# Attention and routed experts: rests of b1 folded into b2, and a new order of the first products

**Trace summary.** One profiled execution on the slowest core, in us unless ns is written; L12 is line 12 of the kernel. 1 busy time (PEld: TensorE's weight loads), 2 busy tenths in 40 slices (PEclk: granted clock), 3 DMA queues, 4 the chain that ended last, 5 costly groups with the idle time before them and its releaser, 6 DMA issues.

```text
span 82.5 us, 1306 instructions
## 1 busy us (share of the span) xinstructions
PE 77.5 (94%) x443; PEld 62.4 (76%) x443; DVE 58.8 (71%) x186; ACT 35.6 (43%) x76; POOL 21.2 (26%) x28
## 2 busy tenths in 40 slices
PE   5969999999999999999999999999999999999950
PEld 5957877866897669759877678769877688599940
DVE  0098997999899879963899769806994099169040
ACT  6016498818900496609002695336004861190000
POOL 2042528238920650060002530320003300600000
PEclk9999999999999999999999999999999999999999
DMA  1879991000000000030000000030000000300003
GB/s 31 271 254 373 397 407 83 0 4 8 0 0 0 0 0 0 0 127 12 0 0 0 0 0 0 0 127 0 0 4 8 0 0 0 127 0 0 0 0 127
DMA packets 1446, 4.87 MB, mean 59 GB/s; under 512 B 160, under 2 KB 416, under 8 KB 1312
## 3 DMA queue, kind: packets, MB, share of 16 engines
q1 hardware_dynamic: 1296, 4.34, 14.1%
q10 hardware_dynamic: 144, 0.45, 1.8%
HBM read 3.75 MB, written 1.05 MB: 58 GB/s over the span
## 4 chain that ended last, share of the span: by engine, by line
PE 88%; DMA 4%; DVE 3%; DVEq 1%; issue 0%
PE ps_hid L672 8%; PE ps_hid L674 8%; PE ps_hid L673 8%; PE ps_y L729 8%; PE ps_y L731 7%; PE ps_y L730 7%; PE ps_hid L702 4%; DMA first_in<-in_first 4%; PE ps_b L782 3%; PE ps_a L782 3%; PE ps_b L820 2%; PE ps_t L834 2%; PE ps_a L816 2%; PE ps_t L831 2%; PE ps_t L763 2%; PE ps_hid L691 1%
## 5 line engine op out<-in xcount | busy, mean ns | idle before, releaser
L450 DVE SCALAR_TENSOR_TENSOR hid_lo<-ps_hid,unit_rest,hid_hi 128x512 fp32r<-128x512 f32 x32 | 22.5, 744 | 11.1 <-ACT hid_hi L366 11.1
L366 ACT ACTIVATE hid_hi<-ps_hid 128x512 fp32r<-128x512 f32 x32 | 16.5, 609 | 6.3 <-PE ps_hid L702 6.3
L672 PE MATMUL ps_hid<-xT_hi,w_hi 128*128 128x512 f32 x28 | 11.5, 411 | 0.0
L674 PE MATMUL ps_hid<-xT_hi,w_lo 128*128 128x512 f32 x28 | 11.1, 395 | 0.0
L673 PE MATMUL ps_hid<-xT_lo,w_hi 128*128 128x512 f32 x28 | 11.0, 394 | 0.0
L729 PE MATMUL ps_y<-hid_hi,w_hi 128*128 128x512 f32 x24 | 10.3, 429 | 0.0
L731 PE MATMUL ps_y<-hid_lo,w_hi 128*128 128x512 f32 x24 | 9.5, 396 | 0.0
L730 PE MATMUL ps_y<-hid_hi,w_lo 128*128 128x512 f32 x24 | 9.5, 394 | 0.0
L318 POOL TENSOR_TENSOR sc_lo<-sc,sc_hi 128x512 fp32r<-128x512 f32 x4 | 5.2, 1290 | 13.9 <-ACT sc_hi L393 13.9
L388 ACT ACTIVATE route<-ps_t 128x512 fp32r<-128x512 f32 x3 | 1.8, 600 | 14.3 <-PE ps_t L794 14.3
L295 POOL TENSOR_TENSOR rstd<-var_eps,minus_half 128x4 f32<-128x4 f32 x3 | 3.0, 1011 | 14.3 <-DVE var_eps L465 14.3
(11 more groups left out here) (147 smaller groups left out, 165.6 us busy)
## 6 DMA issues: line engine op xcount, KB each, us to landing
x_byT<-in_xT SPq DMA_DIRECT2D x1, 1024.0 KB, 10.2
later<-in_later SPq DMA_DIRECT2D x1, 896.0 KB, 8.0
weights<-in_weights SPq DMA_DIRECT2D x1, 768.0 KB, 6.2
outT_d<-outT SPq DMA_DIRECT2D x3, 256.0 KB, 2.3
first_in<-in_first SPq DMA_DIRECT2D x1, 529.5 KB, 3.2
second<-in_second ACTq DMA_DIRECT2D x1, 440.5 KB, 4.1
outT_d<-outT SPq DMA_DIRECT2D x2, 128.0 KB, 1.9
```

The lines of the kernel that those rows point to most:

```text
L366: act.activation(hid_hi[:, b, :], hid_bank(k), ACT.Relu).then_inc(hid_hi_ready, 1)
L450: dve.scalar_tensor_tensor(hid_lo[:, b, :], hid_bank(k), unit_rest[:, b, 0:1].bitcast(F32), hid_hi[:, b, :].bitcast(F32), ALU.max, ALU.sub ...
L672: pe.matmul(acc, w1_hi[:, w], cols(xT_hi, g), start=True, stop=False)
L674: pe.matmul(acc, w1_lo[:, w], cols(xT_hi, g), start=False, stop=False)
```

**Starting point.**

| what | value |
| --- | --- |
| time, median of 3 runs | 84.36 us (84.33 to 84.36) |
| the profiled execution's own time | 84.31 us |
| its span in the profile | 82.5 us |
| TensorE products (PE) busy | 77.5 us, 94% of the span |
| VectorE (DVE) busy | 58.8 us, 71% |
| ScalarE (ACT) busy | 35.6 us, 43% |
| GpSimd (POOL) busy | 21.2 us, 26% |
| share of PE in the chain that ended last | 88% |

**Reference program.**

```python
xn = layernorm(x)
q, k, v = split(xn @ W_qkv.T + b_qkv)
att = (einsum('bqd,bkd->bqk', q, k) / sqrt(128) * M) @ v      # M: 0.99 ** (i - j) where i >= j, no softmax
idx = argmax(xn @ router_w.T + router_b)                      # one of 32 experts for each token
def expert(w1, b1, w2, b2):                                   # 128 -> 32 -> 128
    return relu(relu(xn @ w1 + b1) @ w2 + b2)
out = x + att + expert[idx](xn)
```

**Modification.**

- The constant "rests of b1 times w2" is now computed with the rests as the loaded operand, repeated in 64 columns, and w2 as the moving one, so that it comes out along a row, once on each of b2's 64 rows. It is subtracted from b2 once, and the reduced b2 is rounded and split again. The combinations use a plain 0.0 for their maximum, and the addition of attention loses its extra operand.
- In the head, the first products of the lead are done by halves of 256 columns: first pair of row products, first half of the lead, second pair, second half. ScalarE rounds the first w1 before it takes x's first half out of PSUM, and takes the second half too, which VectorE did.
- The transfer of the weights is cut in two: the rest of w1, then w2. A set-up product goes to another bank.

```diff
-        unit_rest = sb("unit_rest", [P, NB, 2], F32R)
-        rest_out = sb("rest_out", [P, 1])
-        rest_back = sb("rest_back", [P, 1])
+        unit_rest = sb("unit_rest", [P, NB, BR], F32R)
+        b2_less = sb("b2_less", [BR, D])
...
-        set_up, set_up_late = ps_hid[QUAD - 1], ps_hid[QUAD - 2]
+        set_up, set_up_late = ps_hid[QUAD - 1], ps_b
...
-            sp.dma_start(weights[:], weights_d).then_inc(weights_in, 16)
+            sp.dma_start(weights[:, 0:W1_REST], weights_d[:, 0:W1_REST]).then_inc(w1_rest_in, 16)
+            sp.dma_start(weights[:, W1_REST:], weights_d[:, W1_REST:]).then_inc(w2_in, 16)
...
(ScalarE)
+            act.wait_ge(second_landed, 16)
+            w1_early, w1_rest = slice(0, W1_ENDS[0] * P), slice(W1_ENDS[0] * P, E * H)
+            act.activation(w1_hi[:, w1_early], w1_cols(w1_early), ACT.Copy).then_inc(w1_hi_ready, 1)
             act.wait_ge(xT_mm, 1)
             act.activation(xT[0][:, 0:HT, :], xk_first[0], ACT.Copy).then_inc(xT_ready, 1)
             act.activation(xT_hi[:, first(0)], xk_first[0], ACT.Copy).then_inc(xT_hi_ready, 1)
-            act.wait_ge(second_landed, 16)
-            w1_early, w1_rest = slice(0, W1_ENDS[0] * P), slice(W1_ENDS[0] * P, E * H)
-            act.activation(w1_hi[:, w1_early], w1_cols(w1_early), ACT.Copy).then_inc(w1_hi_ready, 1)
-            act.wait_ge(xT_late_ready, 1)
-            act.activation(xT_hi[:, first(1)], xk_first[1], ACT.Copy).then_inc(xT_hi_ready, 1)
             act.wait_ge(setup_mm, 2)
             act.activation(lean_b[:], set_up_late[:, 0:1], ACT.Copy).then_inc(rowb_ready, 1)
+            act.wait_ge(xT_mm, 2)
+            act.activation(xT[0][:, HT:, :], xk_first[1], ACT.Copy).then_inc(xT_late_ready, 1)
+            act.activation(xT_hi[:, first(1)], xk_first[1], ACT.Copy).then_inc(xT_hi_ready, 1)
...
-                    act.wait_ge(rest_mm, 1)
-                    act.activation(rest_out[:], ps_t[:, 0:1], ACT.Copy).then_inc(rest_ready, 1)
-                    act.activation(rest_back[:], ps_t[:, 0:1], ACT.Copy, scale=-1.0).then_inc(rest_ready, 1)
+                    act.wait_ge(rest_ready, 1)
+                    act.activation(b2_parts[0:BR, :], b2_less[:], ACT.Copy).then_inc(b2_hi_ready, 1)
...
(VectorE)
-                dve.scalar_tensor_tensor(cols(attT, n), ps_t[:], rest_back[:], cols(x_byT, n), ALU.add,
-                                         ALU.add).then_inc(att_ready, 1)
+                dve.tensor_tensor(cols(attT, n), ps_t[:], cols(x_byT, n), ALU.add).then_inc(att_ready, 1)
...
-                dve.scalar_tensor_tensor(cols(outT, g), ps_y[:], rest_out[:], cols(attT, g), ALU.max,
+                dve.scalar_tensor_tensor(cols(outT, g), ps_y[:], 0.0, cols(attT, g), ALU.max,
...
-            dve.wait_ge(xT_mm, 2)
-            dve.tensor_copy(xT[0][:, HT:, :], xk_first[1]).then_inc(xT_late_ready, 1)
...
-            dve.wait_ge(b2_hi_ready, 1)
-            low = slice(E, BR)
-            dve.tensor_tensor(b2_parts[low, :], second[low, L_B2:L_B1], b2_parts[low, :].bitcast(F32),
-                              ALU.subtract).then_inc(b2_ready, 1)
...
             hidden_lo(0, 2)
             hidden_lo(0, 3)
+            dve.wait_ge(rest_mm, 1)
+            dve.tensor_tensor(b2_less[:], second[0:BR, L_B2:L_B1], ps_t[0:BR, 0:D], ALU.subtract).then_inc(rest_ready, 1)
             norm_apply(1)
+            dve.wait_ge(b2_hi_ready, 2)
+            low = slice(E, BR)
+            dve.tensor_tensor(b2_parts[low, :], b2_less[low, :], b2_parts[low, :].bitcast(F32),
+                              ALU.subtract).then_inc(b2_ready, 1)
...
(TensorE)
+            def lead_high(h):
+                wait(pe, xT_hi_ready, h + 1)
+                if h == 0:
+                    wait(pe, g_lo_ready, 1)
+                for acc, w in lead:
+                    pe.matmul(acc[:, first(h)], w1_hi[:, w], xT_hi[:, first(h)], start=h == 0, stop=False)
...
             def lead_hidden():
-                wait(pe, rowb_ready, 1)
-                wait(pe, g_lo_ready, 1)
-                for acc, w in lead:
-                    pe.matmul(acc, w1_hi[:, w], cols(xT_hi, 0), start=True, stop=False)
                 key_products(0)
...
-                    part = pe.matmul(ps_t[:, 0:2], w2_hi[:, b * D:(b + 1) * D], unit_rest[:, b, :],
+                    part = pe.matmul(ps_t[0:BR, 0:D], unit_rest[:, b, :], w2_hi[:, b * D:(b + 1) * D],
                                      start=b == 0, stop=b == NB - 1)
...
             def transpose_x(n):
-                if n == 1:
-                    wait(pe, rest_ready, 2)
...
-            pe.wait_ge(roww_ready, 1)
-            row_products(0)
+            first_rows(0)
+            lead_high(0)
+            first_rows(1)
+            lead_high(1)
             lead_hidden()
```

More of the change, by code:

```diff
@@ L39 @@
 HT = NT // 2
+W1_REST = (NB - QUAD) * P
 W1_ENDS = (QUAD, QUAD + 2, NB)
@@ L106, in build @@
         second = sb("second", [P, L_W])
-        weights = sb("weights", [P, (NB - QUAD) * P + NB * D])
+        weights = sb("weights", [P, W1_REST + NB * D])
         later = sb("later", [P, SEQ + TOK - GT])
@@ L182, in build @@
         first_landed, later_in, xT_in = [sem(name) for name in ("first_landed", "later_in", "xT_in")]
-        second_landed, weights_in = [sem(name) for name in ("second_landed", "weights_in")]
+        second_landed, w1_rest_in, w2_in = [sem(name) for name in ("second_landed", "w1_rest_in", "w2_in")]
         out_stored = sem("out_stored")
@@ L233, in w2_cols @@
         def w2_cols(w):
-            return weights[:, (NB - QUAD) * P + w.start:(NB - QUAD) * P + w.stop]
+            return weights[:, W1_REST + w.start:W1_REST + w.stop]
         def half(t, h):
@@ L417, in _ @@
             act.activation(b2_parts[:], second[:, L_B2:L_B1], ACT.Copy).then_inc(b2_hi_ready, 1)
-            act.wait_ge(weights_in, 16)
+            act.wait_ge(w1_rest_in, 16)
             act.activation(w1_hi[:, w1_rest], w1_cols(w1_rest), ACT.Copy).then_inc(w1_hi_ready, 1)
@@ L422, in _ @@
             evacuate_route(0)
+            act.wait_ge(w2_in, 16)
             w2_early, w2_late = slice(0, W2_ENDS[0] * D), slice(W2_ENDS[0] * D, NB * D)
@@ L563, in add_attention @@
                 wait(dve, att_mm, n + 1)
-                wait(dve, rest_ready, 2)
-                dve.scalar_tensor_tensor(cols(attT, n), ps_t[:], rest_back[:], cols(x_byT, n), ALU.add,
-                                         ALU.add).then_inc(att_ready, 1)
+                dve.tensor_tensor(cols(attT, n), ps_t[:], cols(x_byT, n), ALU.add).then_inc(att_ready, 1)
             def combine(g):
@@ L577, in combine_half @@
                 wait(dve, half_mm, h + 1)
-                dve.scalar_tensor_tensor(half(outT, h), last_y(h), rest_out[:], half(attT, h), ALU.max,
+                dve.scalar_tensor_tensor(half(outT, h), last_y(h), 0.0, half(attT, h), ALU.max,
                                          ALU.add).then_inc(half_ready, 1)
@@ L604, in _ @@
             build_gate()
-            dve.tensor_tensor(unit_rest[:], unit_hi[:].bitcast(F32).unsqueeze(2).broadcast_to([P, NB, 2]),
-                              second[:, L_UNIT:L_W].unsqueeze(2).broadcast_to([P, NB, 2]),
+            dve.tensor_tensor(unit_rest[:], unit_hi[:].bitcast(F32).unsqueeze(2).broadcast_to([P, NB, BR]),
+                              second[:, L_UNIT:L_W].unsqueeze(2).broadcast_to([P, NB, BR]),
                               ALU.subtract).then_inc(unit_ready, 1)
-            dve.wait_ge(b2_hi_ready, 1)
-            low = slice(E, BR)
-            dve.tensor_tensor(b2_parts[low, :], second[low, L_B2:L_B1], b2_parts[low, :].bitcast(F32),
-                              ALU.subtract).then_inc(b2_ready, 1)
             dve.wait_ge(rowb_ready, 1)
@@ L674, in hidden @@
                 pe.matmul(acc, w1_lo[:, w], cols(xT_hi, g), start=False, stop=False)
-            def lead_hidden():
-                lead = [(ps_hid[b][:], slice(b * P, (b + 1) * P)) for b in range(QUAD)]
-                wait(pe, rowb_ready, 1)
-                wait(pe, g_lo_ready, 1)
-                for acc, w in lead:
-                    pe.matmul(acc, w1_hi[:, w], cols(xT_hi, 0), start=True, stop=False)
+            lead = [(ps_hid[b], slice(b * P, (b + 1) * P)) for b in range(QUAD)]
+            def lead_high(h):
[4 more added lines that the diff above has]
+                    pe.matmul(acc[:, first(h)], w1_hi[:, w], xT_hi[:, first(h)], start=h == 0, stop=False)
+            def lead_hidden():
                 key_products(0)
                 for acc, w in lead:
-                    pe.matmul(acc, w1_hi[:, w], cols(xT_lo, 0), start=False, stop=False)
+                    pe.matmul(acc[:], w1_hi[:, w], cols(xT_lo, 0), start=False, stop=False)
                 pe.wait_ge(ident_ready, 1)
@@ L690, in lead_hidden @@
                 for acc, w in lead:
-                    pe.matmul(acc, w1_lo[:, w], cols(xT_hi, 0), start=False, stop=False)
```

(14 more changed lines are left out.)

**Predicted.** The prediction took TensorE to bound the kernel and added 0.15 us in the head and 0.2 us for b2's subtraction, 0.35 us with nothing given back, to reach 84.70 us, 8 times in 10 between 84.40 and 85.15.

**Outcome.** Run time went up by 1.2%.

The changed kernel took 85.57 us (median of 7 runs, 85.28 to 86.95) against 84.37 us before (7 runs on the same chip): the ratio is 1.0125, with a 95% interval of 1.0111 to 1.0139, about 1.05 us slower. The profiled execution, at 86.66 us, ran part of the head with TensorE at half clock, as 2 of the 7 did; the ratio leaves those out, and its lines are read here only up to the point where the clock falls.

A forecast was written before the change was run, and what follows sets the result against it.

The forecast's parts named there:

- The head: First products: keys begin about when they did, route products wait for a later one-hot matrix; 0.15 us of delay.
- the prediction's way to the other side: Strongest case for faster: keys and route 0.3 us earlier, outweighing the subtraction, 84.15 us; faster by over 0.2%: 0.12.
- The work on b2: Subtraction for reduced b2 ahead of the second group's four tiles delays TensorE's wait for normalised x by about 0.2 us.
- Both terms: Route products' delay in the head, 0.15 us, and b2's subtraction before the second group's tiles, 0.2 us: together 0.35 us.

**Why the prediction was wrong.**

The prediction gave 84.70 us (84.40 to 85.15), slower by 0.35 us; the kernel became slower by 1.05 us. The direction was right, but by luck for the most part: the sum lacked its largest term, and what it did have came to 0.13 us.

**The main cause, which the prediction did not have.** ScalarE rounds the first w1 earlier, so GpSimd's subtraction that makes w1's low part begins at 6.77 us instead of 8.15 and falls on VectorE's last two normalised tiles of the first x. One of these then takes 1286 ns instead of 346 and ends 0.08 us behind GpSimd's instruction; TensorE waits 0.86 us for it and has nothing behind that could absorb it. With GpSimd made to wait for the tiles, and all else of the change kept, the kernel took 84.56 us: the ratio to before falls from 1.0125 to 1.0015, which is 0.93 us. The early rounding put alone into the kernel before took 85.37 us in its profiled execution, in which a tile was held for 1278 ns with the clock at full speed; of its nine other executions two took 84.35 us, one 85.49 and six 86.65 to 87.07.

**The step that failed.** The prediction named the earlier rounding once, as the way in which the time might become shorter, and followed it to TensorE alone; on VectorE and GpSimd it put its price at nothing, without a reason. It did not ask who else waits for the rounded w1, what that engine would then do earlier, and what it would meet there. The timeline of the kernel before had the answer: GpSimd began at 8.15, straight after the rounding. It even had the collision, in small. These two rows of VectorE and GpSimd are from the kernel before, in the second group:

```profile
28.31 1.53 DVE L485 TENSOR_SCALAR xn<-later,mv,rstd 128x128 f32<-128x128 f32 x4 [0.34 <-POOL rstd L295]
...
28.50 0.75 POOL L306 TENSOR_TENSOR v_lo<-v,v_hi 128x256 fp32r<-128x256 f32 x1 [0.22 <-ACT v_hi L376]
```

Four tiles take 1.53 us here, 1.10 in the group before; one of the four took 759 ns while GpSimd's subtraction ran. It cost nothing there, for TensorE had other work until it transposed these tiles at 31.96 us.

**What the rule is.** In every trace of this study in which GpSimd's subtraction ran over these tiles, one tile was stretched, by more the longer GpSimd's instruction: 1278 to 1427 ns for 512 columns, 759 for 256, 559 for pieces of 128. With 512 and 256 columns the tile ended 0.08 or 0.09 us behind GpSimd's instruction. VectorE's operations that take one operand from PSUM were not held: before, the low part of x (0.42 us at 8.63) ran wholly inside the same subtraction, and took 0.41 to 0.42 with GpSimd idle too. The Trainium skill, SBUF — State Buffer, "Who interferes with whom", says that the two engines share one pair of SBUF ports as an exclusive lock held for a whole instruction, that a tensor_scalar or a cast can take it in the modes that use two ports, and that an operation with at most one SBUF input outside those modes does not contend. The 1286 ns against 346, and the cast's 0.49 us against 0.21 with the subtraction cut in pieces, agree. One instruction does not: in the kernel before, GpSimd's small power that makes the scale (128x2, 0.70 us at 5.93) ran over a whole tile (6.13 to 6.47 us), which took 0.34 us as ever. There the measurement decides: not every GpSimd instruction holds the tiles for the length of its record.

The hold falls on GpSimd too. With the wait put in, its subtraction for the keys' low part took 1.12 us instead of 0.75, because it began while VectorE was at the widened rests of b1 (0.68 us, both operands in SBUF); it took 1.09 to 1.13 in all four profiles with that overlap. It cost nothing there: TensorE came to that low part later.

**The head: the keys even, the route 0.15 us late.** The change puts half of the lead between the two pairs of row products; that covers the second pair's wait for its half of x and adds a change from plain to rounded products. The prediction took the two as even for the keys, and put the route products 0.15 us later, for a one-hot matrix ready 0.5 us later. With GpSimd made to wait, x landed 0.17 us later in the profile (first tile at 6.04 against 5.87). Set against that, the keys came 0.21 us earlier (9.71 against 9.75), not even: the two pairs of row products took 0.44 us each instead of 0.68 and 0.54, and the lead 0.12 us more. But the four products behind the keys, from 10.40 us at 0.23 each, were done at 11.33, and the route products had to wait for the one-hot matrix until 11.60: 0.27 us, which gave the gain back. The matrix itself was 0.25 us later (11.45 against 11.03, less 0.17), half of the estimate. The wait was foreseen; the gain stood only in the prediction's way to the other side, which gave it to the route as well, and whose 0.3 us less 0.2 makes 84.26 us and not 84.15. The net in the gates' products was 12.89 against 12.70, less 0.17: 0.02 us instead of 0.15.

**The work on b2: 0.2 us, and nothing that gives it back.** The prediction let TensorE wait for the second group's normalised x, so that a subtraction ahead of it would cost most of its own length. VectorE's second group of tiles did begin 0.18 us later with the constant's part alone. But TensorE was not waiting for them before: in the profile's chain that ended last its hidden products end at 18.25 us, the last tile ends at 18.16, and it transposed at 18.31. So the transposition came only 0.10 us later. The delay went by another way, which the prediction did not have: GpSimd makes w2's low part behind the same tiles, and the first product of the hidden rows with w2, which waits for it, came 0.28 us later. Nor did all of it stay: from that product to the last one the six profiles with the constant's part take 59.35 to 59.39 us, the two without it 59.52 and 59.53. What gives back these 0.13 to 0.18 us is not shown; the plain maximum and the addition with one operand less, which the prediction set off the path, are in all six. The time with the constant's part alone, 84.47 against 84.43, can't be told from before. That the constant's products themselves would save nothing that is kept was right: from one group's start to the next product they took 0.45 and 0.30 us, against 0.45 and 0.36.

Both terms together were 0.35 us in the prediction; without the collision, the whole change cost 0.13.

**What to carry to other kernels.**

When an instruction is moved forward, list everything that waits for it, on every engine, and lay the new start times over what the other engines do at that time; an off-path engine that starts sooner can hold an engine that is on the path. Look in the trace for the same instruction with two durations (here 336 and 759 ns): it names a collision that a change can move onto the critical path. Where GpSimd and VectorE must both work from SBUF, either put a wait in front of GpSimd's long instruction (84.56 us here), or cut it into pieces (84.82).

**What was unexpected of the hardware.**

In the profiled execution of the changed kernel TensorE's granted clock fell soon after the 0.86 us gap. The stretches of the head (us; busy time and count of PE, PEld, DVE, ACT, POOL; granted clock; share and GB/s of the transfers):

```profile
6.00:8.00 2.00, 1.15 (x7) 0.82 (x7) 1.87 (x5) 1.42 (x6) 1.86 (x2) 1.00 0.95 355
8.00:10.00 2.00, 1.74 (x9) 1.74 (x10) 1.25 (x9) 1.37 (x6) 0.13 (x1) 0.67 1.02 399
10.00:12.00 2.00, 2.00 (x10) 2.00 (x10) 0.83 (x6) 0.22 (x1) 0.00 (x0) 0.50 1.00 418
```

0.50 is the lower of the two levels, 1.2 instead of 2.4 GHz. It cost about 1.4 us more in each such execution (86.66 to 87.07 against 85.3 to 85.6 us). The early rounding alone, in its profiled execution, had a gap of 0.70 us and kept 1.00 in every stretch of the head, so a gap does not always bring it, though six of its ten executions took 86.65 us or more; the kernels without that gap (the one that made GpSimd wait, the one with pieces, and the one with the constant's part alone) showed no execution above 85 us in 24 runs. That the gap brings the half clock is thus likely and not shown.
